# A graph layer on one core: row tiles moved as 128 rows, or as 112 and 13, in place of 125

## The chip, the cores and the metric

The kernel runs on one core of a Trainium2 chip. The metric is the device time in microseconds (us) of one execution; lower is better. Three runs of the kernel before gave 1067.81, 1065.60 and 1067.72 us, median 1067.72 us.

## What is computed

One layer of a graph transformer over N = 1250 nodes with D = 768 features. Cut to what matters:

```python
xn  = layernorm(x)
g   = gat(xn, W1, ...)            # h = xn @ W; e = leaky_relu(e_src[src] + e_dst[dst])
g   = gat(relu(g), W2, ...)       # softmax of e over the edges of a node, sum of h[src] * alpha
mix = linear_attention(xn, Wq, Wk, Wv, Wo, projection)
x   = x + g + mix
xl  = layernorm(x)
out = x + ffn_of_best_expert(xl)  # 4 experts, argmax of xl @ Wg + bg
```

All arithmetic that matters here is float32. The graph is the same for both attention layers.

## The kernel before

1250 nodes are cut into T = 10 row tiles of R = 125 rows. SBUF has P = 128 partitions, so a tile lies in partitions 0 to 124 of a buffer, and partitions 125 to 127 of it are not read by any computation.

The program has three blocks, with a barrier of all engines between them. Block 1 (to about 252 us) takes the layer norm, K and V, and counts the edges. Block 2 (253 to 900 us), where nearly all of the change lies, does in this order: the Q projection, the first attention layer (`g1`), the mixer product with `M_s` (ten tiles, `mix_tile`), and the second attention layer (`g2`). Block 3 (from 900 us) routes the nodes to four experts and runs the expert products.

An attention layer keeps one row of 1250 node scores. It is written to DRAM (`es_d`, line 271 or 1095) and read back by `load_row_s` (line 837) into all partitions at once. `best_dve` (line 861) then finds the largest score of each node, one instruction on VectorE for each of the ten tiles; `shift_dve` makes two more columns from them, which TensorE turns (line 841), SyncE stores to `cc_d` (line 849) and reads back into all partitions (`load_rows`, line 857, two DMAs: the first 250 columns, then 1000). The score passes (`score_act` line 881, `score_dve` line 893) need these rows. Then come five passes (B = 5), each of which multiplies 250 columns of the attention matrix with the features (line 956, 60 matmuls) and these with the weights (line 974, 24 matmuls).

In the first layer the score row is loaded at the start of block 2, ahead of the 2304 KB of Wo, and on the same queue behind both stands a small store of `ks_d` (line 1060) whose result is loaded back as `ksum_row` (line 1062). `norm_q(0)` on VectorE (lines 1276 to 1284) needs `ksum_row`, and TensorE's transposes of the first tile of Q (line 1416) need `norm_q(0)`.

In the mixer phase TensorE runs `mix_tile(t)` for t = 0 to 9: 12 matmuls, recorded as 24, on `mTe[t % 3]`, which SyncE loads from `mT_d` (line 1087 or 1102). From t = 2 on `mix_tile(t)` waits for `m_a >= t - 1`, that is for `add(t - 2)` of VectorE (lines 1342 and 1344), which adds x (loaded by lines 1083, 1090 and 1104) to the product. VectorE's order of work there is written out by hand:

```python
                add(0)
                dve.wait_ge(g2.row_s_ld, 16)
                for t in range(T):
                    g2.best_dve(dve, t)
                    ...
                    if t in (3, 9):
                        add(1 + t // 9)
                g2.shift_dve(dve)
                for t in range(3, 6):
                    add(t)
                g2.first_score_dve(dve)
                add(6)
```

SyncE's queue is in order as well: the store and load of the second layer's score row come ahead of the load of `mTe` for t = 3, and the store and loads of `cc_d` ahead of that for t = 7. Three queues issue DMAs: SyncE (q1), ScalarE (q10) and GpSimd (q0). GpSimd loads the features of the second layer from `x2_d` (line 1135) and then 2304 KB of `W2_s` (line 1137). ScalarE stores `x2_d` (1202), `xa_d` (1208), and in the second layer `x1_d` (1224) and `xl_d` (1226); at the end of block 2 it waits until the last of these have landed. In the profile a buffer's number is left out of its name, so `x_d` is `x1_d` or `x2_d`.

Of the kernel before, what the change touches and what calls it, by code (L numbers as in the profile page):

```python
# [15 lines left out]
P = 128  # L16
N = 1250
D = 768
E = 41250
R = 125  # L20
T = N // R
# [27 lines left out]
ROWS = [(0, 112), (112, R)]  # L49
# [5 lines left out]
def gps_layer(nc, ins, out):  # L55
# [3 lines left out]
    with ctx:  # L59
# [15 lines left out]
        def dram(name, shape, dt=F32):  # L75
            return nc.dram_tensor(name, shape, dt, kind="Internal").ap()
# [1 line left out]

        windows = dram("windows", [NWIN + 1, 2 * WIN], I32)
        mT_d = dram("mT_d", [T, P, K * R])  # L80
        x2_d = dram("x2_d", [N, D])
        xa_d = dram("xa_d", [N, D])
        x1_d = dram("x1_d", [N, D])
        xl_d = dram("xl_d", [N, D])
        wgT_d = dram("wgT_d", [NEXP, D])
# [6 lines left out]
        mem = sb("mem", [P, 51476])  # L92
# [21 lines left out]
        x_all = cut(AT_X, T, D)  # L114
# [692 lines left out]
        class Gat:  # L807
# [26 lines left out]
                self.o_rd = sem(f"product_read_l{l}")  # L834

            def load_row_s(self, sp):
                sp.dma_start(row_s[:R], self.es_d.to_broadcast([R, N])).then_inc(self.row_s_ld, 16)

            def turn_columns_pe(self, pe, bank):
                pe.wait_ge(self.m_step, 5)  # L840
# [9 lines left out]

            def load_rows(self, sp):
                sp.wait_ge(self.cc_st, 16)
                both = mem[:R, AT_R + N:AT_R + 3 * N].rearrange("p (n d) -> p n d", n=2)
                first = slice(0, 2 * R)
                other = slice(2 * R, N)
                for cols, loaded in ((first, self.rows_ld), (other, self.more_ld)):
                    sp.dma_start(both[:, :, cols], self.cc_d[:, cols].unsqueeze(0).to_broadcast([R, 2, cols.stop - cols.start])).then_inc(loaded, 16)

            def best_dve(self, dve, t):

# [193 lines left out]
        with nc.Block() as block:  # L1054
            @block.sync
            def _(sp):
# [8 lines left out]
                                 vT_d[:, n * P:(n + 1) * P].unsqueeze(0).to_broadcast([P, K, P])).then_inc(v_ld, 16)  # L1065
                sp.dma_start(b1_row, b1.partition_broadcast(P)).then_inc(b1ld, 16)

                def store_mT(t):
                    sp.wait_ge(q_Tc, 2 * t + 2)
                    sp.dma_start(mT_d[t], XT[t]).then_inc(mT_st[MT_GROUP[t]], 16)  # L1070
# [9 lines left out]
                    store_mT(t)  # L1080
                sp.dma_start(bo_row, bo.partition_broadcast(P)).then_inc(bold, 16)
                sp.dma_start(bb_row, b2.partition_broadcast(P)).then_inc(bold, 16)
                sp.dma_start(xe[0][:R], x[0:R, :]).then_inc(x5ld[0], 16)
                for g in range(3):
                    sp.wait_ge(mT_st[g], 16 * MT_GROUP.count(g))
                for u in range(3):
                    sp.dma_start(mTe[u], mT_d[u]).then_inc(mld[u], 16)
                sp.wait_ge(g1.o_mm, 2 * B)
                for u in range(1, 3):
                    sp.dma_start(xe[u][:R], x[u * R:(u + 1) * R, :]).then_inc(x5ld[u], 16)  # L1090
                for t in range(3, T):
                    u = t % 3
                    if t == ES2_AFTER + 3:
                        sp.wait_ge(es2_Tc, 1)
                        sp.dma_start(es_d[1].rearrange("o (t r) -> (o t) r", r=R), turned[0:T, 0:R]).then_inc(es2_st, 16)
                        sp.wait_ge(es2_st, 16)
                        g2.load_row_s(sp)
                    if t == TURN2_AFTER + 3:
                        g2.store_columns(sp)
                        g2.load_rows(sp)  # L1100
                    sp.wait_ge(m_mm, t - 2)
                    sp.dma_start(mTe[u], mT_d[t]).then_inc(mld[u], 16)
                    sp.wait_ge(m_a, t - 2)
                    sp.dma_start(xe[u][:R], x[t * R:(t + 1) * R, :]).then_inc(x5ld[u], 16)
                sp.wait_ge(m_mm, T)
                sp.dma_start(wg_row, wgT_d.rearrange("(o e) d -> o e d", o=1).to_broadcast([P, NEXP, D])).then_inc(wgld, 16)
                sp.dma_start(bg_row, bg.partition_broadcast(P)).then_inc(wgld, 16)
# [3 lines left out]
                def rows(t):  # L1111
                    u = t % 2
                    if t >= 2:
                        sp.wait_ge(x1_st[u], t // 2 * 16)
                        sp.wait_ge(xl_rd, t - 1)
                    sp.dma_start(x6[u][:R], xa_d[t * R:(t + 1) * R, :]).then_inc(xald[u], 16)

                rows(0)
                rows(1)
# [8 lines left out]
            @block.gpsimd  # L1128
            def _(pool):
                nc.gpsimd.memset(kvb, 0.0).then_inc(kv_z, 1)  # L1130
                pool.wait_ge(g1.y_mm, 3 * B)
                for b in range(B):
                    for u in range(2):
                        pool.wait_ge(x2_st[u], 16 * (b + 1))
                    pool.dma_start(x_all[:R, 2 * b:2 * b + 2, :], x2_d[2 * b * R:(2 * b + 2) * R, :].rearrange("(t p) d -> p t d", p=R)).then_inc(x2_back, 16)  # L1135
                pool.wait_ge(es4, 4 * B)
                pool.dma_start(W2_s, W2.rearrange("(k p) n -> p k n", p=P)).then_inc(w2ld, 16)
                for t in range(T):
                    u = t % 2
                    pool.wait_ge(l_mv, t + 1)  # L1140
                    nc.gpsimd.tensor_tensor(veps[u][:R], mv[u][:R, 1:2], eps[:R], ALU.add).then_inc(l_ve, 1)
                    pool.wait_ge(l_ve, t + 1)
                    nc.gpsimd.tensor_tensor(rstd[u][:R], veps[u][:R], mhalf[:R], ALU.pow).then_inc(l_rs, 1)

            @block.scalar
            def _(act):
# [51 lines left out]
                def relu(b, u):  # L1198
                    act.wait_ge(g1.o_rd, b * 2 + (u + 1))
                    nc.scalar.activation(x2s[u][:R], x2s[u][:R], ACT.Relu).then_inc(o_r, 1)  # L1200
                    act.wait_ge(o_r, b * 2 + (u + 1))
                    act.dma_start(x2_d[(2 * b + u) * R:(2 * b + u + 1) * R, :], x2s[u][:R]).then_inc(x2_st[u], 16)

                g1.act_all(act, relu, keep_last_qT)

                def store_xa(t):
                    act.wait_ge(m_b, t + 1)
                    act.dma_start(xa_d[t * R:(t + 1) * R, :], xa[t % 4][:R]).then_inc(xa_st[t % 4], 16)

                act.wait_ge(es2_T, 1)  # L1210
                act.wait_ge(g1.cc_st, 16)
# [9 lines left out]
                def store(b, u):  # L1221
                    t = 2 * b + u
                    act.wait_ge(g2.o_rd, t + 1)
                    act.dma_start(x1_d[t * R:(t + 1) * R, :], x6[u][:R]).then_inc(x1_st[u], 16)
                    act.wait_ge(xl_rd, t + 1)
                    act.dma_start(xl_d[t * R:(t + 1) * R, :], xl[u][:R]).then_inc(xl_st[u], 16)

                g2.act_all(act, store)
                for u in range(2):
                    act.wait_ge(x1_st[u], 16 * B)  # L1230
                    act.wait_ge(xl_st[u], 16 * B)

            @block.vector
            def _(dve):
# [99 lines left out]
                g1.dve_all(dve, finish)  # L1334

                def add(t):
                    dve.wait_ge(x5ld[t % 3], t // 3 * 16 + 16)
                    dve.wait_ge(m_mm, t + 1)
                    if t >= 4:
                        dve.wait_ge(xa_st[t % 4], t // 4 * 16)  # L1340
                    bank = MIX_BANKS[t % 2]
                    nc.vector.tensor_tensor(halves(xa[t % 4][:R]), halves(xe[t % 3][:R]), ps[:R, bank:bank + 2, 0:HALF], ALU.add).then_inc(m_a, 1)  # L1342
                    dve.wait_ge(m_a, t + 1)
                    nc.vector.tensor_tensor(xa[t % 4][:R], xa[t % 4][:R], bb_row[:R], ALU.add).then_inc(m_b, 1)
# [21 lines left out]
                def finish_last(b, u):  # L1366
# [10 lines left out]
                    dve.wait_ge(l_rs, t + 1)  # L1377
                    dve.wait_ge(l_mv, t + 1)
                    if b:
                        dve.wait_ge(xl_st[u], b * 16)  # L1380
# [430 lines left out]
```

## Time and profile before

| what | value |
|---|---|
| median of three runs | 1067.72 us |
| the profiled execution, whole | 1064.83 us |
| its span, first to last instruction | 1063.1 us |
| outside the span | 1.7 us |
| TensorE (PE) busy | 965.2 us, 91% of the span |
| VectorE (DVE) busy | 521.0 us, 49% |
| ScalarE (ACT) busy | 210.6 us, 20% |
| GpSimd (POOL) busy | 69.2 us, 7% |
| mean granted TensorE clock | 0.952 of full |
| moved by DMA | 100.00 MB, mean 94 GB/s |

The profile lists busy time of each engine, waits with what ended them, the order of instructions in time, and for any stretch the share of time in which the 16 DMA engines of the core were busy. A DMA share of 1.0 is all 16. A granted clock of 1.00 is 2.4 GHz and 0.50 is 1.2 GHz.

### The profile page before, as it was taken

What the parts mean: (1) busy time and instruction counts of PE and PEld (TensorE: products, weight loads), DVE (VectorE), ACT (ScalarE), POOL (GpSimd) and SP (SyncE); (2) the same over time, 40 slices, a digit from 0 to 9 for tenths busy, and PEclk for the clock granted to TensorE, in tenths of its full rate; (3) what the DMA queues carried; (4) which work ended last, traced back from release to release, by engine and by line L of the source; (5) the groups of instructions that cost most, each with busy time, mean ns of one, the idle gap of its engine ahead of it and who ended that gap; (6) DMA issues with size and microseconds to landing.
All of it is one profiled execution on the core that took longest, in us unless ns stands there. A gap on an engine that the chain in (4) does not pass through costs nothing. (4 is left out here: it accounts for less than half of the span.)

```text
span 1063.1 us, 11174 instructions
## 1 busy us (share of the span) xinstructions
PE 965.2 (91%) x4330; PEld 677.8 (64%) x4331; DVE 521.0 (49%) x822; ACT 210.6 (20%) x349; POOL 69.2 (7%) x111
## 2 busy tenths in 40 slices
PE   7998999998599999999999496999999995699995
PEld 6665667665365677787785253678787783555553
DVE  3778756633686863435313164256657525122322
ACT  4010222222252433133000002022032000113120
POOL 1100000000000000000001000000000000222321
PEclk9999999999799999999999788999999997599998
DMA  9954300003202323000006734372112012823330
GB/s 284 347 169 108 2 1 1 1 1 105 84 29 91 119 58 89 15 15 30 15 15 173 188 121 149 136 241 87 43 45 87 30 59 79 295 89 125 106 103 28
DMA packets 43095, 100.00 MB, mean 94 GB/s; under 512 B 8381, under 2 KB 19110, under 8 KB 42791
## 3 DMA queue, kind: packets, MB, share of 16 engines
q1 hardware_dynamic: 30974, 62.98, 19.7%
q0 software_dynamic: 6048, 20.79, 6.6%
q10 hardware_dynamic: 6024, 15.56, 4.3%
q8 instruction: 33, 0.54, 0.2%
q14 instruction: 16, 0.12, 0.1%
HBM read 76.24 MB, written 29.96 MB: 100 GB/s over the span
## 5 line engine op out<-in xcount | busy, mean ns | idle before, releaser
L144 PE MATMUL ps<-mem 128*125 128x384 f32 (+1 forms) x960 | 330.6, 498 | 31.2 <-DVE mem L1342 16.9
L144 PEld LDWEIGHTS ps<-mem 128*125 128x125 f32 x960 | 178.7, 191 | 154.7 <-issue 33.1
L956 PE MATMUL ps<-mem 125*128 125x250 f32 x1200 | 255.4, 374 | 2.7 <-DVE mem L901 1.6
L956 PEld LDWEIGHTS ps<-mem 125*128 125x128 f32 x1200 | 227.2, 189 | 31.8 <-issue 2.2
L974 PE MATMUL ps<-mem 128*125 128x384 f32 x480 | 157.3, 486 | 0.7 <-ACT mem L1155 0.7
L974 PEld LDWEIGHTS ps<-mem 128*125 128x125 f32 x480 | 88.7, 187 | 63.6 <-ACT mem L1155 1.0
L901 DVE SCALAR_TENSOR_TENSOR mem<-mem 125x2500 f32<-125x2500 f32 x10 | 27.6, 2762 | 100.4 <-PE ps L956 99.9
L881 ACT ACTIVATE mem<-mem,es 125x250 f32<-125x250 f32 x100 | 42.7, 493 | 141.8 <-DVE mem L1381 60.7
L1771 PE MATMUL ps<-mem 128*128 x156 | 53.8, 503 | 1.3 <-ACT mem L1624 0.7
L1752 PE MATMUL ps<-mem 128*128 x156 | 54.3, 505 | 0.6 <-issue 0.6
L457 DVE TENSOR_TENSOR mem<-mem 128x2560 f16<-128x2560 f16 (+1 forms) x50 | 50.9, 1078 | 0.0
L907 DVE TENSOR_REDUCE z_part<-mem 125x250 f32<-125x2500 f32 x10 | 45.5, 4549 | 5.4 <-DMA bg_row<-L_ffn_bg 5.4
L1752 PEld LDWEIGHTS ps<-mem 128*128 128x128 f32 x156 | 30.8, 198 | 22.9 <-issue 3.4
L1771 PEld LDWEIGHTS ps<-mem 128*128 128x128 f32 x156 | 29.9, 195 | 22.5 <-issue 4.4
L942 ACT ACTIVATE mem<-ps 128x500 f32<-128x500 f32 x30 | 17.3, 583 | 134.1 <-PE ps L956 134.1
L861 DVE CUSTOM_DVE_ANT_0 mem<-mem 125x1250 f32<-125x1250 bf16 x20 | 29.2, 1458 | 29.0 <-DMA mem<-es_d 23.2
L1702 DVE TENSOR_TENSOR mem<-ps,mem 128x768 f32<-128x768 f32 x13 | 12.4, 957 | 57.0 <-PE ps L1771 57.0
L1388 DVE CUSTOM_DVE_ANT_0 mem<-mem 125x768 f32<-125x768 f32 x40 | 38.3, 958 | 1.4
L1697 DVE TENSOR_TENSOR mem<-ps,mem 128x384 f32<-128x384 f32 x13 | 7.2, 558 | 46.1 <-PE ps L1752 46.1
L434 DVE TENSOR_TENSOR mem<-ps,mem 125x384 f32<-125x384 f32 x20 | 10.2, 552 | 34.7 <-PE ps L144 34.7
L1135 POOL DMA_DIRECT2D mem<-x_d x5 | 5.9, 1181 | 327.5 <-PE ps L956 303.7
L443 DVE TENSOR_TENSOR mem<-ps,mem 125x768 f32<-125x768 f32 x10 | 9.6, 957 | 34.0 <-PE ps L144 33.9
(208 smaller groups left out, 809.1 us busy)
## 6 DMA issues: line engine op xcount, KB each, us to landing
mem<-L_ffn_W SPq DMA_DIRECT2D x8, 1152.0 KB, 12.1
x_d<-mem ACTq DMA_DIRECT2D x20, 375.0 KB
mem<-L_gnn_W SPq DMA_DIRECT2D x3, 2304.0 KB, 21.3
mT_d<-mem SPq DMA_DIRECT2D x10, 375.0 KB, 2.7
mem<-x SPq DMA_DIRECT2D x10, 375.0 KB
mem<-mT_d SPq DMA_DIRECT2D x10, 375.0 KB, 14.2
mem<-x_d POOLq DMA_DIRECT2D x5, 750.0 KB, 13.7
xa_d<-mem ACTq DMA_DIRECT2D x10, 375.0 KB
```

What stands on the lines that cost most here:

```text
L144: last = nc.tensor.matmul(ps[:R, bank + a, 0:HALF + a * more], lhs[:, k, :], w[:, k, a * HALF:(a + 1) * HALF + a * more], start=(k == 0), ...
L457: nc.vector.tensor_tensor(to[b % 3].rearrange("p s (n w) -> p s n w", w=2), keys[:, b, :, :].unsqueeze(2).to_broadcast([P, BS, n // 2, 2]) ...
L861: nc.vector.tensor_tensor_reduce(out=row_2[:R], in0=penalty[:R, t, :], in1=row_s[:R], scale=1.0, scalar=-3e38, op0=ALU.add, op1=ALU.max, a ...
L881: nc.scalar.activation(e2_buf[j % 4][:R], row_2[:R, b * 2 * R:(b + 1) * 2 * R], ACT.Identity, bias=es02[:R, j:j + 1]).then_inc(self.slope_ ...
L901: nc.vector.scalar_tensor_tensor(att[:R], e_buf[:R], 1.0, counts[:R, :, b * 2 * R:(b + 1) * 2 * R], ALU.min, ALU.mult).then_inc(self.att_r ...
L907: nc.vector.tensor_reduce(z_part[:R], att[:R].rearrange("p t n -> p n t"), AX_X, ALU.add).then_inc(self.z_sum, 1)
L942: nc.scalar.activation(yb[:, 2 * n:2 * n + 2, :].rearrange("p k n -> p (k n)"), ps[:, n, 0:4 * R], ACT.Copy).then_inc(self.y_rd, 1)
L956: last = nc.tensor.matmul(ps[:, n, k % 2 * 2 * R:(k % 2 + 1) * 2 * R], x_all[:R, j, k * P:(k + 1) * P], att[:R, j, :], start=(j == 0), sto ...
L974: last = nc.tensor.matmul(ps[:R, 4 + 2 * u + a, 0:HALF], yb[:, k, u * R:(u + 1) * R], w[:, k, a * HALF:(a + 1) * HALF], start=(k == 0), st ...
L1388: nc.vector.tensor_tensor_reduce(out=junk6[:R], in0=xl[u][:R], in1=wg_row[:R, e, :], scale=1.0, scalar=0.0, op0=ALU.mult, op1=ALU.add, acc ...
L1752: last = nc.tensor.matmul(ps[:, 4 + u, 0:FH], xlT[u][:, k, :], F1_l[:, k, ds(who[u] * FH, FH)], start=(k == 0), stop=(k == K - 1))
L1771: last = nc.tensor.matmul(ps[:, 2 * u + a, 0:HALF], hT[u][:, k, :], F2_l[:, k, ds(who[u] * D + a * HALF, HALF)], start=(k == 0), stop=(k = ...
```

## The change

The DRAM buffers `x2_d` and `xa_d` get a slot of 128 rows for every tile, so that a tile can be stored and loaded with all 128 partitions. Every load that spread a row over 125 partitions (`load_row_s`, `load_rows`) now spreads it over 128. Loads of x take 128 rows from row 125 t on, three more than the tile has; the last tile, which has no rows behind it, is loaded as 112 and 13 rows. The stores of `x1_d` and `xl_d`, whose rows block 3 gathers by their node numbers, are each split into 112 and 13 rows (`ROWS`), on two DMAs that count together. The three more rows that are moved are read by nothing.

```diff
-        x2_d = dram("x2_d", [N, D])
-        xa_d = dram("xa_d", [N, D])
+        x2_d = dram("x2_d", [T, P, D])
+        xa_d = dram("xa_d", [T, P, D])
...
-                sp.dma_start(row_s[:R], self.es_d.to_broadcast([R, N])).then_inc(self.row_s_ld, 16)
+                sp.dma_start(row_s, self.es_d.to_broadcast([P, N])).then_inc(self.row_s_ld, 16)
...
-                both = mem[:R, AT_R + N:AT_R + 3 * N].rearrange("p (n d) -> p n d", n=2)
+                both = mem[:, AT_R + N:AT_R + 3 * N].rearrange("p (n d) -> p n d", n=2)
...
-                    sp.dma_start(both[:, :, cols], self.cc_d[:, cols].unsqueeze(0).to_broadcast([R, 2, cols.stop - cols.start])).then_inc(loaded, 16)
+                    sp.dma_start(both[:, :, cols], self.cc_d[:, cols].unsqueeze(0).to_broadcast([P, 2, cols.stop - cols.start])).then_inc(loaded, 16)
...
+                def load_x(t):
+                    if t + 1 < T:
+                        sp.dma_start(xe[t % 3], x[t * R:t * R + P, :]).then_inc(x5ld[t % 3], 16)
+                    else:
+                        for lo, hi in ROWS:
+                            sp.dma_start(xe[t % 3][lo:hi], x[t * R + lo:t * R + hi, :]).then_inc(x5ld[t % 3], 16)
...
-                    sp.dma_start(x6[u][:R], xa_d[t * R:(t + 1) * R, :]).then_inc(xald[u], 16)
+                    sp.dma_start(x6[u], xa_d[t]).then_inc(xald[u], 16)
...
-                    pool.dma_start(x_all[:R, 2 * b:2 * b + 2, :], x2_d[2 * b * R:(2 * b + 2) * R, :].rearrange("(t p) d -> p t d", p=R)).then_inc(x2_back, 16)
+                    pool.dma_start(x_all[:, 2 * b:2 * b + 2, :], x2_d[2 * b:2 * b + 2].rearrange("t p d -> p t d")).then_inc(x2_back, 16)
...
-                    act.dma_start(x2_d[(2 * b + u) * R:(2 * b + u + 1) * R, :], x2s[u][:R]).then_inc(x2_st[u], 16)
+                    act.dma_start(x2_d[2 * b + u], x2s[u]).then_inc(x2_st[u], 16)
...
-                    act.dma_start(xa_d[t * R:(t + 1) * R, :], xa[t % 4][:R]).then_inc(xa_st[t % 4], 16)
+                    act.dma_start(xa_d[t], xa[t % 4]).then_inc(xa_st[t % 4], 16)
...
-                    act.dma_start(x1_d[t * R:(t + 1) * R, :], x6[u][:R]).then_inc(x1_st[u], 16)
+                    for lo, hi in ROWS:
+                        act.dma_start(x1_d[t * R + lo:t * R + hi, :], x6[u][lo:hi]).then_inc(x1_st[u], 16)
                     act.wait_ge(xl_rd, t + 1)
-                    act.dma_start(xl_d[t * R:(t + 1) * R, :], xl[u][:R]).then_inc(xl_st[u], 16)
+                    for lo, hi in ROWS:
+                        act.dma_start(xl_d[t * R + lo:t * R + hi, :], xl[u][lo:hi]).then_inc(xl_st[u], 16)
```

The instructions of TensorE, VectorE and GpSimd stay the same, in the same order. SyncE's queue, in the mixer phase from the store of the second layer's score row (`es_d`) to the load of `mTe` for t = 7, before:

```order
L1095 DMA es_d<-mem 10x125
L837 DMA mem<-es_d 125x1250
L1102 DMA mem<-mT_d 128x750
L1104 DMA mem<-x 125x768
L1102 DMA mem<-mT_d 128x750
L1104 DMA mem<-x 125x768
L1102 DMA mem<-mT_d 128x750
L1104 DMA mem<-x 125x768
L1102 DMA mem<-mT_d 128x750
L1104 DMA mem<-x 125x768
L849 DMA cc_d<-mem 20x125
L857 DMA mem<-cc_d 125x2x250
```

and now (line 1070 is `load_x`):

```order
L1102 DMA es_d<-mem 10x125
L837 DMA mem<-es_d 128x1250
L1109 DMA mem<-mT_d 128x750
L1070 DMA mem<-x 128x768
L1109 DMA mem<-mT_d 128x750
L1070 DMA mem<-x 128x768
L1109 DMA mem<-mT_d 128x750
L1070 DMA mem<-x 128x768
L1109 DMA mem<-mT_d 128x750
L1070 DMA mem<-x 128x768
L849 DMA cc_d<-mem 20x125
L857 DMA mem<-cc_d 128x2x250
```

Only the number of partitions has changed; nothing has moved past anything. ScalarE's queue in the last pass of the second layer, from the copies of the product (line 942) to the end of the block, before (`x_d` is `x1_d`):

```order
L942 ACTIVATE mem<-ps 128x500 x3
L1224 DMA x_d<-mem 125x768
L1226 DMA xl_d<-mem 125x768
L1224 DMA x_d<-mem 125x768
L1226 DMA xl_d<-mem 125x768
```

and now:

```order
L942 ACTIVATE mem<-ps 128x500 x3
L1232 DMA x_d<-mem 112x768
L1232 DMA x_d<-mem 13x768
L1235 DMA xl_d<-mem 112x768
L1235 DMA xl_d<-mem 13x768
L1232 DMA x_d<-mem 112x768
L1232 DMA x_d<-mem 13x768
L1235 DMA xl_d<-mem 112x768
L1235 DMA xl_d<-mem 13x768
```

Each store has become two, twenty DMAs more over the five passes.

## Rows read from the trace of the kernel before

**Rows 1.** What TensorE waited for: us in total, times, longest.

```profile
PE ps L144 <- DVE mem L1342: 16.9, 1, 16.9
...
PE ps L1416 <- DVE mem L1284: 11.7, 1, 11.7
PE ps L144 <- DMA mem<-mT_d: 8.9, 1, 8.9
```

**Rows 2.** Busy time by stretch: length, five engines, granted clock, DMA share, GB/s.

```profile
40.00:45.00 5.00, 5.00 (x17) 2.84 (x16) 2.05 (x4) 0.00 (x0) 0.02 (x1) 1.00 1.04 349
...
597.00:602.00 5.00, 0.00 (x0) 0.00 (x0) 0.00 (x0) 0.00 (x0) 0.00 (x0) 0.70 1.02 255
...
607.00:612.00 5.00, 0.00 (x0) 0.00 (x0) 4.89 (x7) 0.00 (x0) 0.00 (x0) 0.50 0.32 124
...
572.98:682.05 109.07, 83.27 (x243) 46.80 (x241) 43.27 (x62) 7.92 (x14) 2.03 (x2) 0.86 0.47 146
...
899.00:899.40 0.40, 0.00 (x0) 0.00 (x0) 0.00 (x0) 0.00 (x0) 0.00 (x0) 0.50 0.19 77
```

**Rows 3.** DMA issues: queue, KB each, us to landing.

```profile
mem<-ks_d SPq DMA_DIRECT2D x1, 384.0 KB, 3.8
...
mT_d<-mem SPq DMA_DIRECT2D x10, 375.0 KB, 2.7
```

**Rows 4.** The stores of `xl_d`, all ten, issue to landing.

```profile
DMA to landing us min/median/max: 3.8/4.1/5.1
```

**Rows 5.** Timeline of the mixer phase: start, length, instruction, idle before and its end.

```profile
581.32 0.28 SPq L1095 DMA_DIRECT2D es_d<-mem  x1
...
586.12 1.15 POOL L1135 DMA_DIRECT2D mem<-x_d  x1 [23.86 <-DMA x_d<-mem]
586.88 0.26 SPq L837 DMA_DIRECT2D mem<-es_d  x1
...
587.27 0.88 POOL L1137 DMA_DIRECT2D mem<-L_gnn_W  x1
...
606.21 1.46 DVE L861 CUSTOM_DVE_ANT_0 mem<-mem 125x1250 f32<-125x1250 bf16 x1 [23.24 <-DMA mem<-es_d]
...
613.33 18.86 PE L144 MATMUL ps<-mem 128*125 128x384 f32 x48 [16.85 <-DVE mem L1342]
...
623.11 0.95 DVE L1342 TENSOR_TENSOR mem<-mem,ps 125x768 f32<-125x768 f32 x1
```

**Rows 6.** The same timeline, from the second stall of the phase to its end.

```profile
632.13 15.64 PE L144 MATMUL ps<-mem 128*125 128x384 f32 x48
...
632.68 0.28 SPq L849 DMA_DIRECT2D cc_d<-mem  x1
...
638.95 0.87 SPq L857 DMA_DIRECT2D mem<-cc_d  x2
639.86 2.15 SPq L1102 DMA_DIRECT2D mem<-mT_d  x1
...
656.72 25.33 PE L144 MATMUL ps<-mem 128*125 128x384 f32 x72 [8.95 <-DMA mem<-mT_d]
```

**Rows 7.** Start of block 2: timeline rows of the `ks_d` chain.

```profile
257.87 0.27 SPq L1060 DMA_DIRECT2D ks_d<-mem  x1
...
268.89 0.35 SPq L1062 DMA_DIRECT2D mem<-ks_d  x1
...
276.38 1.49 PE L1416 MATMUL ps<-ident,mem 125*128 125x125 f32 x6 [11.72 <-DVE mem L1284]
```

**Rows 8.** Tenths of DMA share in 40 slices of 250 to 280 us.

```profile
DMA  0000031769999999999433310048879899400009
```

**Rows 9.** End of block 2: timeline rows of the last store and of VectorE.

```profile
894.35 0.26 ACTq L1226 DMA_DIRECT2D xl_d<-mem  x1
...
898.35 0.16 DVE L1391 TENSOR_TENSOR logits<-lg,bg_row 125x4 f32<-125x4 f32 x1
...
900.43 0.19 DVE L1651 TENSOR_REDUCE mem<-logits 125x10 f32<-125x40 f32 x1 [1.92 <-PEq L1054]
```

More of the change, by code:

```diff
@@ L1082, in _ @@
                 sp.dma_start(bb_row, b2.partition_broadcast(P)).then_inc(bold, 16)
-                sp.dma_start(xe[0][:R], x[0:R, :]).then_inc(x5ld[0], 16)
+                load_x(0)
                 for g in range(3):
@@ L1089, in _ @@
                 for u in range(1, 3):
-                    sp.dma_start(xe[u][:R], x[u * R:(u + 1) * R, :]).then_inc(x5ld[u], 16)
+                    load_x(u)
                 for t in range(3, T):
@@ L1103, in _ @@
                     sp.wait_ge(m_a, t - 2)
-                    sp.dma_start(xe[u][:R], x[t * R:(t + 1) * R, :]).then_inc(x5ld[u], 16)
+                    load_x(t)
                 sp.wait_ge(m_mm, T)
@@ L1113, in rows @@
                     if t >= 2:
-                        sp.wait_ge(x1_st[u], t // 2 * 16)
+                        sp.wait_ge(x1_st[u], t // 2 * 32)
                         sp.wait_ge(xl_rd, t - 1)
-                    sp.dma_start(x6[u][:R], xa_d[t * R:(t + 1) * R, :]).then_inc(xald[u], 16)
+                    sp.dma_start(x6[u], xa_d[t]).then_inc(xald[u], 16)
                 rows(0)
@@ L1223, in store @@
                     act.wait_ge(g2.o_rd, t + 1)
-                    act.dma_start(x1_d[t * R:(t + 1) * R, :], x6[u][:R]).then_inc(x1_st[u], 16)
+                    for lo, hi in ROWS:
+                        act.dma_start(x1_d[t * R + lo:t * R + hi, :], x6[u][lo:hi]).then_inc(x1_st[u], 16)
                     act.wait_ge(xl_rd, t + 1)
-                    act.dma_start(xl_d[t * R:(t + 1) * R, :], xl[u][:R]).then_inc(xl_st[u], 16)
+                    for lo, hi in ROWS:
+                        act.dma_start(xl_d[t * R + lo:t * R + hi, :], xl[u][lo:hi]).then_inc(xl_st[u], 16)
                 g2.act_all(act, store)
                 for u in range(2):
-                    act.wait_ge(x1_st[u], 16 * B)
-                    act.wait_ge(xl_st[u], 16 * B)
+                    act.wait_ge(x1_st[u], 32 * B)
+                    act.wait_ge(xl_st[u], 32 * B)
             @block.vector
@@ L1336, in add @@
                 def add(t):
-                    dve.wait_ge(x5ld[t % 3], t // 3 * 16 + 16)
+                    dve.wait_ge(x5ld[t % 3], t // 3 * 16 + (16 if t + 1 < T else 16 * len(ROWS)))
                     dve.wait_ge(m_mm, t + 1)
@@ L1379, in finish_last @@
                     if b:
-                        dve.wait_ge(xl_st[u], b * 16)
+                        dve.wait_ge(xl_st[u], b * 32)
                     nc.vector.tensor_scalar(xl[u][:R], x6[u][:R], mv[u][:R, 0:1], rstd[u][:R], ALU.subtract, ALU.mult).then_inc(xl_rd, 1)
```

## The prediction

> **What bounds the kernel now.** I read the waits of TensorE (PE) first, because it is busy for 91% of the span. Three of them are long, and all three lie in block 2: 16.9 us for `add` of VectorE in the mixer phase, 11.7 us for `norm_q` at the start of the block, 8.9 us for a load of `mTe` in the mixer phase [rows 1]. Together 37.5 us. The reader should ask of each what was late behind it. The busy time by stretch tells that for the mixer phase: it is 109.07 us long, PE is busy for 83.27 of them, and its mean clock is 0.86 [rows 2]. While PE stands still, a DMA is what everything waits for, and the DMA share reads 0.32 at 124 GB/s in one stretch, when in block 1 it reads 1.04 at 349 GB/s [rows 2]. 0.32 is 5 of 16 engines (5/16 = 0.31), at 124/5 = 25 GB/s each. I take this as the mark of the transfers with 125 partitions: they run on five engines, and those with 128 run on all. The landing times fit: 2.7 us for a store of 128 rows to `mT_d` [rows 3], 4.1 us (never under 3.8) for one of 125 rows and 375 KB to `xl_d` [rows 4].
>
> The Trainium skill, page "DMA: Bandwidth & Descriptors", section "Why a DMA increments its semaphore by 16 and not by 1", says that such a DMA uses the largest number of engines up to 16 that divides the slowest dimension: 5 for 125, 16 for 128 and 112, 13 for 13. The share of 0.32 agrees for 125; that 112 rows get 16 is shown by no row here.
>
> **Part 1, the second layer's score row.** `es_d` is stored at 581.32, the load of 610 KB is issued at 586.88, and VectorE starts `best_dve` at 606.21 [rows 5]: 5.56 us for a store of 5 KB and 19.33 us for the load. 610 KB on five engines at 25 GB/s each is 5 us; the rest is what shares those engines, stores of `x2_d` and `xa_d`, loads of x, and what of GpSimd's queue falls on them. Now:
> - The store. With the five engines no longer clogged it should land like the quickest comparable, 2.7 us [rows 3]; the other bound is the 5.56 us of before. I take 2.9, so the load is issued at 584.2 (bounds 584.0 to 586.9).
> - The load, 640 KB on 16 engines. From below: a broadcast of 384 KB with nothing beside it lands in 3.8 us [rows 3], and 256 KB more at 349 GB/s are 0.7, so 4.5. From above: GpSimd's last load of features and `W2_s` waited for the store of `x2_d` until 586.12 [rows 5]; they come some 7 us sooner now, so that 768 + 2304 KB on another queue run from about 580. If the row gets no share before these are through, all of it (3.8 MB at the 255 GB/s of the crowded stretch, [rows 2]) ends at about 580 + 15 = 595, and lands at 597. In between, with half of 255 GB/s, it is 5.1 + 2.2 = 7.3 us. I take this, since two queues are at work: landing at 591.5 in place of 606.2.
>
> What PE makes of it: the second half of the ten `best_dve` ends with `add(2)`, at 623.11 + 0.95 = 624.06, which is 17.85 us behind the row's landing; tile 4 and the small transposes end 8.07 us later, at 632.13; two tiles take 15.64 us at full clock, so tiles 5 to 9 take 39.1 [rows 5, 6]. Without a second stall the phase ends 65.0 us after the row's landing, as the three rows add up: 606.21 + 65.0 = 671.2. With the row at 591.5 it ends at 656.5. The row moves the end by 14.7 us. PE's wait of 16.85 does not vanish: tile 3 starts 7.1 us after the row, at 598.6, against the 596.5 at which PE was free, and tile 4 then waits for `add(2)` from 606.4 to 609.4. These two gaps, 2.1 and 3.0 us, are inside the 65.0. PE's clock had fallen within 597 to 602 after it stopped at 596.5 (0.70), and 48 matmuls took 18.86 us where they take 15.64 warm [rows 2, 5, 6]; before, those 3.2 us were hidden behind `add(2)`. A fall in the second gap would be on the path and cost 0 to 2 us; I charge 1.0. Balance of part 1: 13.7 us.
>
> **Part 2, the second stall.** `cc_d` is stored at 632.68 and loaded from 638.95; `mTe` for t = 7 is issued behind these 1.2 MB at 639.86 and PE gets it at 656.72 [rows 6]. PE waits 8.95 us, and the clock that fell makes 72 matmuls take 25.33 us where 1.5 x 15.64 = 23.46 would do: another 1.9. Sum 10.8 us. Now tile 7 is wanted 15.64 us after tile 5 starts. The store goes out 0.55 us after that start, lands in 2.7 to 6.3 us (as [rows 3], and as before), 1.2 us of issues follow, and `mTe` then stands behind 1.28 MB, 3.7 us at 349 GB/s, plus 2.7 to 3.8 us to land. That is 10.9 to 15.6 us: in time at both ends, at the upper one just so. I take the whole 10.8. Next in line is `add(6)`, which tile 8 needs; the score passes ahead of it get their rows earlier by the same loads, and take about 6 us, so it ends before tile 7 does.
>
> The further loads of x and stores of `xa_d` are no longer than before, and nobody waited for them; GpSimd's loads only start sooner. All of this costs nothing as long as five engines were the limit.
>
> **Part 3, the start of block 2.** The store of `ks_d`, issued at 257.87, is 3 KB and lands only at 268.89, because it stands on its engines behind the score row (125 rows) and Wo [rows 7]. In 40 slices of 0.75 us the DMA share is 0.9 to 1.0 until 263.5 and then 0.3 to 0.4 for five slices, 3.75 us, until about 267.3 [rows 8]: five engines finish what the other eleven do not have. Spread over 16, these 3.75 us become 3.75 x 0.33 = 1.2. Gain 2.5 us (bounds 1.5 and 4), and the whole chain to `norm_q` and PE at 276.38 [rows 7] moves with it, since VectorE and PE had nothing else to do.
>
> **Part 4, the end of block 2.** The last store of `xl_d` is issued at 894.35, VectorE is through at 898.51, and block 3 starts on VectorE at 900.43 [rows 9]. The DMA share is still 0.19 in 899.0 to 899.4 [rows 2], so the store ends last. On 16 engines 375 KB are some 2 us shorter and VectorE's last instruction sets the end. Gain 1.0 us, between 0.2 (the second issue of 0.26 us and a slow barrier) and 1.5. The other 19 extra DMAs of ScalarE cost 0.26 us each on a queue that waits for PE anyway.
>
> The Trainium skill speaks against this part: "DMA: Bandwidth & Descriptors", section "Rules for kernel authors", calls two transfers to disjoint partition ranges not worth it, since they serialize on the same engines. By it, part 4 would be a loss of the issue, 0.3 us, and the sum 1.3 us smaller; no row here has such a pair at a place that somebody waits for.
>
> **Sum.** 13.7 + 10.8 + 2.5 + 1.0 = 28.0 us. Against the profiled execution's own 1064.83 us (span 1063.1 and 1.7 around it) that is 1036.8; the median of the runs shown is 2.9 us above it, so 1067.7 - 28.0 = 1039.7. I forecast **1039.5 us**.
>
> **Rivals.**
> 1. *The row is late for another reason: all DMA together is the limit.* Then `W2_s`, which now starts sooner, takes the bandwidth, and the row lands at 597 to 601 in place of 591.5. For it: the stretch of 597 to 602 had a share of 1.02 and only 255 GB/s [rows 2]. Against: that was with five engines clogged and eleven waiting for little else. Price 5.5 to 9.5 us: 1045 to 1049. Chance 0.13.
> 2. *The second stall stays.* If the small store of `cc_d` or the 1 MB row load is slow in itself, `mTe` for t = 7 is late again. Of the 10.8 us all but a few come back: 1045 to 1050. For it: my upper bound leaves no slack. Against: at 632 nothing but five-engine transfers was under way. Chance 0.08.
> 3. *It goes further.* The row lands after 4.5 us at 588.7, no fall of the clock in the gap, `ks_d` 4 us: 2.8 + 1.0 + 1.5 + 0.5 more, 1034. PE's own work allows no more: ten tiles at 7.82 us and 0.6 of transposes are 78.8 us in place of 109.07 [rows 2], so at most 30.3 + 4 + 1.5 = 35.8, 1032. Chance 0.12, below 1035.
> 4. *It does nothing but cost.* The mark of 0.32 belongs to something else, such as the queue or the source, so that 128 partitions move no faster. Then the only change on the path is the last pair of stores, where block 3 waits for the second: 0.26 us of issue and, if it runs only behind the first, another 2.7 us to land. 1068 to 1071. It decides from the point at which parts 1 to 3 bring under 1 us together. For it: no transfer with 125 and one with 128 rows of the same tensor stand side by side. Against: `mT_d` lands in 2.7 us from the same SBUF at the same size. Chance 0.04: 0.02 slower, 0.01 the same, 0.01 a little faster.
>
> **How the numbers follow.** The forecast, 1035 to 1045, has 0.63; rival 3 has 0.12, rival 1 0.13, rival 2 0.08, rival 4 0.04. The range of 8 in 10 is 1033 to 1048: it leaves out the most of rival 4, the tails of 1 and 2, and the last of 3. About 0.2% (2 us) is what a measurement of this kernel can tell from no change. Faster by more 0.97, within 0.01, slower 0.02.
>
> **What would show it.** DMA shares above 0.32 in the stretches of the mixer phase, and none that stay at 0.32; `best_dve` of the second layer starting near 591 (part 1), no wait of PE for `mT_d` (part 2), the mixer phase 84 to 87 us long in place of 109; `ks_d` landing near 266 (part 3); 0.6 to 1.2 us between VectorE's last logit and block 3 (part 4). I am wrong if the shares rise and the row still lands after 597, or if PE stands as long for a new reason.

## The result, and the profile after

| | before | changed |
|---|---|---|
| median of 4 runs | 1066.66 us | 1031.46 us |
| lowest to highest | 1064.27 to 1067.81 | 1030.28 to 1033.44 |
| profiled execution, its span | 1064.83, 1063.1 | 1033.44, 1031.7 |

The ratio is 0.9675, with a 95% interval of 0.9649 to 0.9700: the change takes 35 us off (32 to 37). The forecast was 1039.5 and its range began at 1033.0, so the time lies 1.5 us below the range, on the right side of the kernel before.

What TensorE waited for in the changed kernel (in total, times, longest; line 1351 is `add`, 1425 the transposes of Q), which answers to [rows 1]:

```profile
PE ps L1425 <- DVE mem L1293: 6.8, 1, 6.8
...
PE ps L144 <- DVE mem L1351: 5.0, 2, 4.6
```

The wait for `mT_d` is gone. The mixer phase and one stretch of it (length, five engines, granted clock, DMA share, GB/s), which answer to [rows 2]:

```profile
568.03:653.81 85.78, 80.79 (x243) 45.66 (x241) 43.27 (x62) 7.93 (x14) 1.56 (x2) 0.96 0.50 178
...
607.00:612.00 5.00, 4.98 (x16) 2.96 (x17) 3.26 (x8) 0.00 (x0) 0.00 (x0) 1.00 0.80 246
```

The phase takes 85.8 us in place of 109.1. The share in the stretch is 0.80 in place of 0.32, though other transfers are under way there, since everything has moved ahead. The mark itself is better looked for in stretches of 2 us. The kernel before stays at 0.32 to 0.34 from 628 to 642. The changed kernel shows no such run: it reads 0.33 once, from 574 to 576, at 43 GB/s. Its timeline, which answers to [rows 5, 6]:

```profile
576.37 0.31 SPq L1102 DMA_DIRECT2D es_d<-mem  x1
...
581.82 0.34 SPq L837 DMA_DIRECT2D mem<-es_d  x1
...
589.02 1.46 DVE L861 CUSTOM_DVE_ANT_0 mem<-mem 125x1250 f32<-125x1250 bf16 x1 [10.99 <-DMA mem<-es_d]
...
596.13 10.50 PE L144 MATMUL ps<-mem 128*125 128x384 f32 x24 [4.61 <-DVE mem L1351]
...
614.94 38.87 PE L144 MATMUL ps<-mem 128*125 128x384 f32 x120
...
615.49 0.29 SPq L849 DMA_DIRECT2D cc_d<-mem  x1
...
617.78 0.93 SPq L857 DMA_DIRECT2D mem<-cc_d  x2
618.75 0.49 SPq L1109 DMA_DIRECT2D mem<-mT_d  x1
```

The load of the score row takes 7.20 us (19.33 before), but the small store ahead of it still takes 5.45 (5.56). From tile 5 on PE runs all 120 records in one piece. The start of block 2, which answers to [rows 7]:

```profile
257.63 0.33 SPq L1060 DMA_DIRECT2D ks_d<-mem  x1
...
263.78 0.34 SPq L1062 DMA_DIRECT2D mem<-ks_d  x1
...
271.17 0.65 PE L1425 MATMUL ps<-ident,mem 125*128 125x125 f32 x2 [6.76 <-DVE mem L1293]
```

and the end of block 2, which answers to [rows 9]:

```profile
866.10 0.77 ACTq L1235 DMA_DIRECT2D xl_d<-mem  x2
...
870.10 0.16 DVE L1400 TENSOR_TENSOR logits<-lg,bg_row 125x4 f32<-125x4 f32 x1
...
870.59 0.20 DVE L1660 TENSOR_REDUCE mem<-logits 125x10 f32<-125x40 f32 x1 [0.32 <-PEq L1054]
```

Two traces of each kernel (the second ones are e5 and e1 below) cut the span at six landmarks; each entry is a difference of two starts in the timeline, in us:

| stretch | before | before, e5 | changed | changed, e1 | means differ by |
|---|---|---|---|---|---|
| block 1, to the load of the score row | 253.1 | 252.8 | 252.9 | 253.1 | 0.0 |
| start of block 2 to the mixer phase | 319.8 | 319.1 | 315.1 | 314.0 | 4.9 |
| mixer phase, to line 956 | 110.2 | 112.7 | 86.9 | 86.5 | 24.7 |
| second layer's passes, to the last logit | 215.2 | 215.2 | 215.2 | 215.2 | 0.0 |
| last logit to block 3 | 2.1 | 2.1 | 0.5 | 0.5 | 1.6 |
| block 3, to the end of the span | 162.7 | 161.5 | 161.1 | 157.6 | 2.7 |

Together 33.9 us. The medians differ by 35.2; the 1.3 us between the two are not found in any stretch.

### The profile page after: what moved, and what is told of

Same layout as the page of the kernel before. It is cut to its first block and busy times, and to the rows that moved or that the text cites. A ratio compares the mean times of both kernels' runs of the same rounds, so it can differ in the third digit from the quotient of the medians.

```text
span 1031.7 us, 11195 instructions
## 1 busy us (share of the span) xinstructions
PE 960.8 (93%) x4330; PEld 676.0 (66%) x4331; DVE 521.1 (51%) x822; ACT 210.6 (20%) x349; POOL 66.9 (6%) x111
## 5 line engine op out<-in xcount | busy, mean ns | idle before, releaser
L144 PE MATMUL ps<-mem 128*125 128x384 f32 (+1 forms) x960 | 326.4, 493 | 10.4 <-DVE mem L1351 5.0
L1711 DVE TENSOR_TENSOR mem<-ps,mem 128x768 f32<-128x768 f32 x13 | 12.4, 957 | 56.4 <-PE ps L1780 56.4
L443 DVE TENSOR_TENSOR mem<-ps,mem 125x768 f32<-125x768 f32 x10 | 9.6, 957 | 34.0 <-PE ps L144 33.9
L1330 DVE SCALAR_TENSOR_TENSOR mem<-ps,rz,mem 125x768 f32<-125x768 f32 x10 | 10.2, 1018 | 31.1 <-PE ps L974 16.5
```

Source lines behind the costliest of these rows:

```text
L144: last = nc.tensor.matmul(ps[:R, bank + a, 0:HALF + a * more], lhs[:, k, :], w[:, k, a * HALF:(a + 1) * HALF + a * more], start=(k == 0), ...
```

## The experiments

The theory: a DMA with 125 partitions runs on five of the 16 engines and one with 128 on all; a small transfer waits for what stands ahead of it on the engines that it uses; and each of the three places where somebody waits for such a transfer gives its own part of the gain. The first set takes the change apart.

**e1**, the changed kernel again. 

> The changed kernel itself, timed in five rounds, since the three steps of it below are to be added up against it. Theory (five engines for 125 partitions; every step sized from the trace): the gain over the kernel before is 31 to 33 us, as between the two profiled executions (31.4), and the 35.2 between the medians is in part luck of the runs; block 3 alone gave 1.1 us between the two profiles because the granted clock rose sooner there, and should land on either side from run to run. Rival: the profiler hides some of the gain, and it stays at 34 to 36 us.

Median 1031.11 us of 6 runs beside 1066.14 of 16 runs before, ratio 0.9669 (0.9641 to 0.9696): 35 us again, the rival's size but not its reason, since this profiled execution took 1028.58 us, 36.2 below that of before. A single pair of traces can't be read to 2 us: the changed kernel's runs here span 1027.9 to 1032.5, those of before 1062.4 to 1073.2, and the profiled execution of before, 1064.83, was a quick one.

**e2**, broadcasts only:

```diff
-sp.dma_start(row_s[:R], self.es_d.to_broadcast([R, N]))
+sp.dma_start(row_s, self.es_d.to_broadcast([P, N]))
...
-both = mem[:R, AT_R + N:AT_R + 3 * N]
+both = mem[:, AT_R + N:AT_R + 3 * N]
```

> The kernel before with only the two broadcasts (score row, and the rows of cc_d) on 128 partitions; tiles still move as 125 rows. Theory (each 125-partition transfer sits on five engines): the start of block 2 gains the whole of its 5.0 us; in the mixer phase the row itself is faster, but shares five engines with stores and loads of 125 rows, so it lands 10 to 14 us after issue against 19.3 before and 7.2 in the changed kernel; the load of mTe for t = 7 no longer stands behind 1.2 MB on five engines but behind loads of x that do, so PE waits 0 to 4 us there. Time 1044 to 1052. Rival (all DMA together is the limit): the row lands no sooner than 17 us after issue and the mixer phase stays above 100 us.

1040.54 us, ratio 0.9751 (0.9724 to 0.9779), better than the 1044 to 1052 expected. The start gains all it does with the whole change (315.0 us to the mixer phase). The row lands 9.6 us after its issue, just under the 10 to 14 expected, and PE waits 4.4 us for `mT_d`, just over the 0 to 4. The mixer phase takes 95.8 us. The small store of `cc_d` still needs 9.6 us here, where it needs 6.3 before and 2.3 in every run in which tiles move as 128 rows: the broadcasts alone do not free it.

**e3**, the reverse: the changed kernel with these two edits taken back. 

> The changed kernel with the two broadcasts back at 125 partitions; tiles move as 128 rows. Theory: nothing changes at the start of block 2 (ks_d lands 11 us after issue, as before). In the mixer phase the row of 610 KB on five engines has these nearly for itself and lands 9 to 13 us after issue; the 1.2 MB of cc_d take 10 us on five engines, and mTe for t = 7 behind them makes PE wait 0 to 3 us. Time 1046 to 1056. The gains of e2 and e3 together exceed that of the whole change, since either one clears part of the queue on the five engines. Rival (the row's own spread is all that counts): 1060 or more.

1050.50 us, ratio 0.9851 (0.9825 to 0.9878). The start is as before (319.9), the row lands after 11.2 us, and the mixer phase takes 100.0 us. The wait for `mT_d` is 7.1 us, more than the 0 to 3 expected: 1.2 MB on five engines keep `mTe` late by themselves. e2 and e3 gain 25.6 and 15.6 us, 41 together against 35 for both at once, as they should if each clears the same five queues.

**e4**, only the first layer's score row on 128 partitions. 

> The kernel before with only the first layer's score row on 128 partitions. Theory: ks_d lands 5.9 us after its issue in place of 10.7, norm_q and PE start 5.0 us sooner, and all of it reaches the end: 1061 to 1062.5, a gain of 4.5 to 5.5 us. Rival (the prediction's sizing, the aggregate of the 16 engines stays as it was): 2.5 us, 1064. Second rival (the early gain is lost in the Q projection, where VectorE is 80 to 90% busy): under 1 us.

1060.97 us, ratio 0.9943 (0.9918 to 0.9968): a gain of 5.2 us (3.4 to 8.7) where the prediction's own sizing said 2.5. `ks_d` lands after 6.1 us, and what the start gives reaches the end.

**e5**, the kernel before again. 

> The kernel before itself, for a second trace of it, to see which parts of the gain are the change's and which are one execution's. Theory: start of block 2 to the mixer phase 320 us, mixer phase 110 us (109 to 111), last logit to block 3 2.1 us, each within 0.6 us of the first trace; block 3, whose first products run at 1.2 GHz, differs by up to 4 us between executions. Rival (the change makes block 3 quicker): block 3 takes 157.5 us or more again, as in the first trace (157.9), where the changed kernel took 156.3 and 152.8.

The mixer phase took 112.7 us, more than the 109 to 111 expected, since the row landed 21.9 us after issue. Block 3, to the end of the issue of its last DMA, took 156.7 us, neither the rival's 157.5 nor clear of the changed kernel's 156.3. Part of it is set by when the granted clock rises in the first expert products. Three stretches, each from 30 to 40 us after the start of block 3, of the kernel before, the changed kernel and e1:

```profile
930.43:940.43 10.00, 9.94 (x36) 6.03 (x34) 1.12 (x2) 1.17 (x2) 0.77 (x1) 0.84 0.04 18
```

```profile
900.59:910.59 10.00, 9.53 (x40) 5.89 (x38) 1.11 (x2) 2.15 (x5) 1.42 (x2) 0.95 0.09 27
```

```profile
899.29:909.29 10.00, 9.46 (x42) 6.01 (x41) 1.11 (x2) 3.98 (x7) 1.90 (x2) 1.00 0.21 63
```

The mean clock is 0.84, 0.95 and 1.00. The 16 kept traces tell what of this is the change's; six of them have `x1_d` and `xl_d` stored whole (before, e2, e4, e5, e9 and e13), ten have the pair. Block 3 falls into three pieces:

- The first expert product of 24 matmuls takes 9.5 to 10.8 us in the six and 9.6 to 11.0 in the ten, but for e1 with 8.00. That is the clock's rise, and it does not go with the change.
- From its end to the transposes near the end of the block (start 1033.62 before, 1002.19 in the changed kernel) it is 94.88 or 94.89 us in all six and 94.25 to 94.27 in all ten. These 0.6 us go with the stores, since e9 differs from the changed kernel in the stores alone and has 94.88. By which path is not shown.
- The last product runs at a clock that has fallen in some executions and not in others, which makes 23.6 to 23.7 us or 22.0 of the end. It had fallen in five of the six and in four of the ten, too few to call it the change's.

**e6 to e8**, how many engines. In the changed kernel the second layer's score row is loaded into 125, 126 or 127 partitions:

```diff
-sp.dma_start(row_s, self.es_d.to_broadcast([P, N]))
+rows = P if self is g1 else 127   # 125 in e6, 126 in e7
+sp.dma_start(row_s[:rows], self.es_d.to_broadcast([rows, N]))
```

> The changed kernel with only the second layer's score row loaded into 125 partitions again. Theory (a DMA uses the largest number of engines up to 16 that divides the number of partitions: 5): the row lands 9 to 12 us after issue (7.2 in the changed kernel), the mixer phase is 2 to 5 us longer. Rival (only multiples of 16 are spread over all engines, any other number is served by five): the same here.

> The changed kernel with the second layer's score row loaded into 126 partitions. Theory (largest divisor up to 16: 14 engines): the row lands 7 to 8.5 us after issue, nearly as with 128. Rival (only multiples of 16 spread): as with 125, 9 to 12 us.

> The changed kernel with the second layer's score row loaded into 127 partitions. Theory (largest divisor up to 16: 1 engine, which at 25 GB/s needs 635000/25000 = 25 us): the row lands 26 to 35 us after issue, PE waits some 20 us more than in the changed kernel, and the time is 1048 to 1062. Rival (only multiples of 16 spread): as with 125, 9 to 12 us, 1032 to 1037. Rival (the number of partitions does not matter, the slots and their alignment in DRAM do): 7.2 us and no change in all three.

Issue of the load and start of `best_dve` on 125, 126 and 127 partitions:

```profile
581.68 0.27 SPq L838 DMA_DIRECT2D mem<-es_d  x1
...
593.27 1.46 DVE L862 CUSTOM_DVE_ANT_0 mem<-mem 125x1250 f32<-125x1250 bf16 x1 [15.40 <-DMA mem<-es_d]
```

```profile
580.80 0.32 SPq L838 DMA_DIRECT2D mem<-es_d  x1
...
589.53 1.46 DVE L862 CUSTOM_DVE_ANT_0 mem<-mem 125x1250 f32<-125x1250 bf16 x1 [12.57 <-DMA mem<-es_d]
```

```profile
581.59 0.23 SPq L838 DMA_DIRECT2D mem<-es_d  x1
...
611.49 1.46 DVE L862 CUSTOM_DVE_ANT_0 mem<-mem 125x1250 f32<-125x1250 bf16 x1 [33.26 <-DMA mem<-es_d]
```

11.6, 8.7 (just over the 8.5 expected) and 29.9 us, and 7.2 with 128. In e8 the rate between other transfers is 25 to 28 GB/s, one engine's, and PE waits 28.1 us for `add`. The times, of one run each, are 1036.55, 1034.15 and 1054.90 us. Of the rules set out beforehand only that of the largest divisor up to 16 gives this order (5, 14, 1 and 16 engines); it is the rule of the Trainium skill, "DMA: Bandwidth & Descriptors", section "Why a DMA increments its semaphore by 16 and not by 1", and the three rows agree with it.

**e9**, `x1_d` and `xl_d` stored whole:

```diff
 ...        # x1_d likewise
-for lo, hi in ROWS:
-    act.dma_start(xl_d[t * R + lo:t * R + hi, :], xl[u][lo:hi]).then_inc(xl_st[u], 16)
+act.dma_start(xl_d[t * R:(t + 1) * R, :], xl[u][:R]).then_inc(xl_st[u], 16)
```

> The changed kernel with x1_d and xl_d stored whole again, 125 rows on one DMA each. Theory (part 4 of the prediction, by the traces 1.6 us): block 3 starts 2.1 us after VectorE's last logit in place of 0.5, nothing else moves, 1032 to 1034. Rival (a pair of DMAs on disjoint partitions serializes, so the split gains nothing): 0.5 us stays, no difference.

Last logit of VectorE and start of block 3:

```profile
869.22 0.16 DVE L1398 TENSOR_TENSOR logits<-lg,bg_row 125x4 f32<-125x4 f32 x1
871.52 0.20 DVE L1658 TENSOR_REDUCE mem<-logits 125x10 f32<-125x40 f32 x1 [2.14 <-PEq L1054]
```

2.3 us, against 0.5 with the pair: the split gains 1.8 us here, and the 0.6 us of block 3 told of under e5. The median, 1035.58 (ratio 0.9712, 0.9678 to 0.9746), is above the 1032 to 1034 expected; its interval overlaps with that of e1. The Trainium skill ("DMA: Bandwidth & Descriptors", "Rules for kernel authors") calls two transfers to disjoint partition halves not worth it, as both halves use all 16 engines, and says to use one transfer of 128 partitions. The prediction set this rule against its part 4. It does not fit this pair: the choice here was between 112 and 13 rows, by the divisor rule on 16 and 13 engines, and 125 rows on five, and the split gained.

**e10**, GpSimd's load of W2 held back:

```diff
 pool.wait_ge(es4, 4 * B)
+pool.wait_ge(g2.row_s_ld, 16)
 pool.dma_start(W2_s, ...)
```

> The changed kernel with GpSimd's load of W2 (2304 KB) held until the second layer's score row has landed. Theory (with 128 rows everywhere all 16 engines share one rate, and the store of 5 KB of es_d takes 5.4 us because W2 and the last features are in front of it): the store lands in 2.5 to 4 us, the row 4.5 to 5.5 us after its issue, VectorE starts best_dve 3 to 5 us sooner and the mixer phase is that much shorter, 82 to 84 us; 1026.5 to 1028.5. Rival (the store of es_d is slow in itself, ten rows of 500 bytes): the store keeps its 5.2 us, the row alone is 2 us quicker. Second rival (W2 late becomes the bound): PE waits for W2 in the first pass of the second layer; against it, that product starts 70 us later.

```profile
574.92 0.31 SPq L1102 DMA_DIRECT2D es_d<-mem  x1
577.55 0.34 SPq L837 DMA_DIRECT2D mem<-es_d  x1
...
581.81 1.46 DVE L861 CUSTOM_DVE_ANT_0 mem<-mem 125x1250 f32<-125x1250 bf16 x1 [5.24 <-DMA mem<-es_d]
```

1024.97 us, ratio 0.9614 (0.9577 to 0.9651), better than the 1026.5 to 1028.5 expected. The store lands in 2.6 us in place of 5.4, the row in 4.3 in place of 7.2, and the mixer phase takes 81.1 us. This is the step at which part 1 of the prediction was too hopeful: once the stores of `x2_d` are quick, the last load of features and W2 behind it are issued at 574.21 and 574.93 in the changed kernel, ahead of the store of 5 KB at 576.37, where before they came behind it (586.12 and 587.27 against 581.32, [rows 5]).

**e11**, in the changed kernel, the store and load of `ks_d` ahead of the first score row and Wo:

```diff
-g1.load_row_s(sp)
-sp.dma_start(Wo_s, ...)
 sp.wait_ge(ks_Tc, 1)
 sp.dma_start(ks_d..., turned[0:K])
 sp.wait_ge(ks_st, 16)
 sp.dma_start(ksum_row, ...)
+g1.load_row_s(sp)
 ...        # the two loads of vrow
+sp.dma_start(Wo_s, ...)
```

> The changed kernel with the first layer's score row and Wo issued behind the ks_d chain instead of ahead of it. Theory (the 3 KB store of ks_d lands when what is ahead of it on its engines has been moved): it lands 2.3 to 3 us after issue in place of 6.15, ksum_row 3.8 us later, so norm_q(0) starts at 264 to 265 in place of 267.6 and PE at 267.5 to 268.5; if PE stands short enough its clock does not fall to 1.2 GHz, which gives up to 2 us more. Gain 3 to 5 us: 1026 to 1028. Rival (the store is slow because it is DRAM and small): it keeps 5 us or more and nothing is gained. Second rival (Wo or the score row is late): PE waits at the first product with Wo, and the gain is gone.

1025.96 us, ratio 0.9630 (0.9595 to 0.9665), at the lower edge of the 1026 to 1028 expected.

```profile
256.36 0.30 SPq L1058 DMA_DIRECT2D ks_d<-mem  x1
257.54 0.36 SPq L1060 DMA_DIRECT2D mem<-ks_d  x1
```

With nothing ahead of it the store lands in 1.2 us, half of what I expected, and PE waits 1.9 us in place of 6.8.

**e12**, both, and `add(2)` behind the seventh `best_dve` instead of the tenth. 

> All together on top of the changed kernel: W2 held, the ks_d chain first, and add(2) three best_dve earlier (behind the seventh in place of the tenth), so that tile 4 of the mixer does not wait for it. Theory: the gains of the two runs before add up (they lie 300 us apart), 6 to 9 us, and the third edit takes away 1 to 3 us of PE's gap ahead of tile 4: mixer phase 79.5 to 81 us where PE's own work is 78.8; 1021 to 1025, a ratio of 0.958 to 0.962 to the kernel before. Rival (one phase gives the gain back, since DVE's shift and scores come later by add(2)): no better than the sum of the two.

1019.33 us of 6 runs, ratio 0.9567 (0.9540 to 0.9593), the best of all and below the 1021 to 1025 expected: 46 us below the kernel before as timed beside it, and 12 below the changed kernel, which was timed with another set. e10 and e11 lie 6.1 and 5.2 us below e1's median, 11.3 together, so the times do not show what the third edit adds; in the mixer phase it is 2.2 us (78.9 to line 956, against 81.1 in e10). The mixer phase is at its floor, with PE busy all the time at full clock:

```profile
563.82:641.62 77.80, 77.80 (x243) 44.61 (x241) 43.29 (x62) 7.93 (x14) 1.57 (x2) 1.00 0.56 196
```

**e13 and e14** ask why the start of block 2 gave 4.9 us and not 2.5. e13 is the kernel before with the first score row issued behind the load of `ksum_row`, so that Wo alone is ahead of the store; e14 the changed kernel with that row on 127 partitions.

> The kernel before with the first layer's score row (125 partitions) issued behind the load of ksum_row, so that Wo alone stands ahead of the store of ks_d. Theory (a), the broadcast slows all that runs beside it: Wo moves at 380 GB/s or more from its first microsecond, is through about 6.5 us after its issue, and ks_d lands 2.3 to 3.5 us after its own issue (11.0 before, 6.1 with 128 partitions). Rival, the first microseconds of any large load are slow: Wo starts at 240 to 300 GB/s here too, takes 8 to 9 us, and ks_d lands 4 to 5 us after issue.

> The changed kernel with the first layer's score row loaded into 127 partitions. Theory (b), the small store waits for what its own engines hold: one engine has all 635 KB of the row and 147 KB of Wo, 782 KB at 21 to 25 GB/s are 31 to 37 us, and ks_d lands 27 to 34 us after its issue (6.1 in the changed kernel); PE's wait grows by as much, 1052 to 1062. Rival, the store waits for the total of the bytes: 6 to 7 us and no change.

The kernel before, and e13 in two stretches, first with Wo alone and then with the row and others under way:

```profile
255.50:261.50 6.00, 6.00 (x22) 3.40 (x22) 5.87 (x17) 0.27 (x1) 0.00 (x0) 1.00 0.96 241
```

```profile
255.00:260.00 5.00, 5.00 (x18) 2.86 (x17) 4.90 (x15) 0.27 (x1) 0.00 (x0) 1.00 1.00 396
263.00:268.00 5.00, 0.33 (x2) 0.19 (x2) 2.10 (x4) 1.42 (x3) 0.00 (x0) 0.88 1.01 225
```

The share is 0.96 to 1.01 in all three, and the rate 241, 396 and 225 GB/s. Wo moves at 396 when the broadcast is not there, and the engines count as busy at little over half of that rate when it is. `ks_d` landed 4.6 us after its issue. That is outside my 2.3 to 3.5 and inside the rival's 4 to 5, but the rival's reason, a slow start of any large load, is ruled out by the 396 GB/s. Wo alone is under way until about 260. The one run took 1060.56 us, beside 1064.40 of one run before. In e14:

```profile
257.50 17.97 SPq L1061 DMA_DIRECT2D ks_d<-mem  x1
...
287.76 0.35 SPq L1063 DMA_DIRECT2D mem<-ks_d  x1
```

The 3 KB need 30.3 us, since one of their engines holds the whole row; PE waits 30.9 us and the time is 1054.91 us. So the small store waits for its own engines alone. How far a broadcast slows what runs beside it depends on more than its being there. Three more stretches: e14 at the start of block 2, where Wo runs beside a row on one engine; the changed kernel in the mixer phase, while the row on 128 partitions runs beside W2; and e2, where that row has landed and GpSimd's queue (features in 125 rows, then W2) has most of the traffic.

```profile
255.50:261.50 6.00, 6.00 (x24) 3.57 (x23) 5.87 (x15) 0.27 (x1) 0.00 (x0) 1.00 0.98 347
```

```profile
581.82:589.02 7.20, 7.20 (x24) 4.16 (x23) 0.00 (x1) 0.00 (x0) 0.00 (x0) 1.00 1.00 400
```

```profile
591.00:596.00 5.00, 0.00 (x0) 0.00 (x0) 4.90 (x7) 0.00 (x0) 0.00 (x0) 0.74 1.02 247
```

With the row on one engine the rate falls little (347 GB/s), beside W2 in the changed kernel hardly at all (400), and it can be as low with no row under way (247). So the slowing is shown for the row beside Wo at the start of block 2, and not for every broadcast. Why it comes, whether by the one source row that all partitions read or otherwise, was not tried.

## Why the prediction missed its range

**The mechanism** was right in its main lines: five engines for 125 partitions (e6 to e8), three places where somebody waits, and what is next behind each. It is not the whole of it, since GpSimd's loads of 125 rows fill all engines and are slow in another way (see the last section); how much of part 1 hangs on that was not tried apart. Three of its steps missed: the landing of the small store of `es_d` in part 1, the size of part 3, and block 3, which had no term.

**Part 1** forecast 13.7 us. On the clock of the kernel before, the row was to land at 591.5; it landed at 589.02 + 4.95 (the mixer phase began that much earlier) = 594.0. The store's 2.9 us were wrong: 5.45, for the reason that e10 shows. The prediction had named it for the load but not for the store, though its own "from about 580" for features and W2 lies ahead of the store at 581.32. The load's 7.3 us were right to 0.1 us, but with luck: it was worked out as half of 255 GB/s, and the engines moved 400 GB/s while the row was under way. (The 640 KB of the row are 625 in the unit in which the old row has 610; this is worth 0.1 us.) The rule "the phase ends 65.0 us after the row" gave 659.0; the phase ended at 653.81 + 4.95 = 658.8. The 1.0 us for a fall of the clock in the second gap was not needed: PE took 10.50 us for tile 3, with the low clock hidden behind `add(2)`, and the gap ahead of tile 4 shrank to 0.4 (1.2 in e1). So 12.2 us by the row, 12.4 by the end of the phase.

**Part 2** forecast 10.8 us and the whole stall is gone. The store of `cc_d` lands in 2.3 us, under the lower bound of 2.7. Parts 1 and 2 together: 24.5 forecast, 23.3 between the first two traces, 24.7 between the means of two.

**Part 3** is the term of the sum that failed by size, and by itself it is enough to leave the range. It forecast 2.5 us with 4 as the upper bound; it was 4.9, and e4 alone measured a gain of 5.2 at the end. The step took the DMA share of 0.9 to 1.0 for work done at full rate and spread only the tail of 3.75 us. (The slices of [rows 8] put that tail from 264.25 to 268.0, one slice later than the prediction read them, and its last slice reads 0.1; its length stays.) But the engines moved only 241 GB/s until 261.5. The bytes of one engine would have told it: 122 KB of the row and 144 of Wo against 39 and 144. At the 21 GB/s at which the first amount drained in 13 us (from about 254.3 to 267.3), the 83 KB less are 4.0 us by estimate. The other 0.9 us may come from the broadcast, which is over sooner (the changed kernel moved 285 GB/s from 255.5 to 258 and 412 from there to 262); no run takes it apart.

**Part 4** forecast 1.0 with 1.5 as the bound; 1.6 between the traces, 1.8 in e9.

**Block 3** had no term, which puts it at zero without a reason. Two traces of each give 2.7 us. By the 16 traces, 0.6 of these are the change's, through the stores of part 4. The rest is mostly the moment of the clock's rise, above all in e1, and is not shown to be the change's.

In numbers: 28.0 forecast; 24.7 + 4.9 + 1.6 + 2.7 = 33.9 by the traces. Part 3 is short by 2.4 us, part 4 by 0.6, block 3 by 2.7, parts 1 and 2 together by 0.2. Another 1.3 us lie between the traces and the medians, and the forecast started from a median of 1067.7 that is now 1066.7. With part 3 at its measured size the forecast would have been 1037, and the range, moved with it, would have reached down to about 1031. The lower end was also too tight in itself: it was built from this one trace, while executions of one kernel differ by 5 us and more, and the gain between the medians is known only to 2.5 us either way.

**The rivals.** Rival 1 (all DMA together is the limit) had a true part: W2 does come sooner and cost 3 us each for the store and the row (e10), but the row landed at 594 on that clock, not at 597 or later. Rival 2, the second stall stays, is false for the whole change and true for e3 (7.1 us). Rival 3, it goes further, is where the time fell, and even a little below its 1032. Three of its four terms came, though they are the small ones: no cost of the clock (1.0), at least 1.5 for `ks_d` and 0.5 at the end of the block. The largest, a row that lands 2.8 us sooner, did not. Its floor for the mixer phase, 78.8 us, was 1.0 too high (77.80 in e12). Rival 4, that it only costs, is false.

## What to carry to other kernels

Look at a DMA share that stays flat: 0.32 over several stretches says that the number of partitions leaves engines idle. Move whole 128 rows, even if some are not used, or split at a multiple of 16. Size a transfer by what is ahead of it on its own engines, in bytes, and not by the busy share; then issue the small transfer that somebody waits for first, and hold the megabytes that nobody needs yet (e12 is a further 12 us below the changed kernel by order alone).

## What was not expected of the hardware

- One partition fewer can cost four times: 29.9 us for 127 partitions, 7.2 for 128, 8.7 for 126.
- A full busy share is not a rate. At a share of 0.96 to 1.02 the engines moved 241 GB/s with Wo beside a row on five engines, 396 with Wo alone, 400 with the row on 16 engines beside W2, and 247 with the row landed and mostly GpSimd's queue under way.
- GpSimd's queue gains too. Five microseconds of each kernel in which its loads of features are all but alone, of 125 rows and of 128:

```profile
563.00:568.00 5.00, 5.00 (x17) 2.96 (x16) 1.65 (x2) 0.84 (x1) 0.00 (x0) 1.00 0.99 246
```

```profile
556.00:561.00 5.00, 5.00 (x17) 2.86 (x16) 0.51 (x1) 0.00 (x0) 0.00 (x0) 1.00 1.01 410
```

The 125 rows keep all the engines busy (0.99, not the mark of 0.32) and move 246 GB/s; the 128 rows move 410 at the same share. A load of 750 KB that landed in 13.7 us lands in 5.8 as 768 KB. The rows of the DMA issues, before and after:

```profile
mem<-x_d POOLq DMA_DIRECT2D x5, 750.0 KB, 13.7
```

```profile
mem<-x_d POOLq DMA_DIRECT2D x5, 768.0 KB, 5.8
```

The packets of that queue fell from 6048 to 4688. Why 125 rows are slower at the same share, and what this has in the gain, was not tried apart.
